# Rope on the raw projections, norm last, on-chip part copies: one fused attention and window-layer kernel

## The edit

- Rope: VectorE multiplies the raw projection in PSUM by the cos and sin tables (two products per q or k), without waiting for the norm; GpSimd then adds the two and multiplies the sum by the reciprocal norm in place. Before, VectorE normed PSUM into SBUF, VectorE did cos and GpSimd sine (one of 12 the other way), and GpSimd the sum (one of 12 on VectorE).
- "newton" stands close behind "log", ahead of the rope products.
- All "weights" products are GpSimd's (5 of 10 before); all PSUM copies "wT", "v", "ropeT" are ScalarE's (7 were VectorE's). The row bias at the end goes to GpSimd.
- The bf16 parts are copied within SBUF by one transfer a term; the columns of the main q and k weights are reordered on the way in. The copies through DRAM fall away.
- Main attention: query tile 1 leaves out key tile 0 in the maxima (2 units of 2 heads become 1 of 4, 256 keys to 128), and key tile 0 is seen only by queries from 256 on (4 units of 320 columns become 2 of 512). "pm" has 9 buffers instead of 8 shared by 11 units.
- Every PSUM bank is stated in ORDER (@), 7 banks for all, no separate pair for q and k.
- The first tile of x comes with the identity in the first transfer (128 KB), the other three (192 KB) after it; before, all x (256 KB) and the constants (192 KB) came ahead of the weights. The second layer's weights are issued after the main parts' copies. Rope tables are made in two pieces.

```diff
+FREE = {"xcopy": "D", "v": "A", "wT": "A", "pv": "A", "add": "P", "norm": "P", "weights": "P", "mcopy": "D",
+        "tables": "P", "mscale": "P", "rows": "P", "mqkv": "A", "ropeT": "A", "centre": "A"}
...
+        def norm(eng, st):
 
             _, n, w = st
+            b, hs = n % 2, slice(FH * w, FH * w + FH)
+            eng.wait_ge(s_rn, n + 1)
+            eng.wait_ge(*ready("sum", n, w))
+            eng.tensor_tensor(qk[:, b, hs, :], qk[:, b, hs, :],
+                              rn[:, b, hs].rearrange("p (h a) -> p h a", a=1).to_broadcast([P, FH, FD]), ALU.mult)\
+                .then_inc(made_by("qk", n, w), 1)
...
-                elif kind == "norm":
-                    _, n, w = st
-                    dve.wait_ge(s_rn, n + 1)
-                    dve.tensor_tensor(
-                        qkn[:, b, hs, :], bank(("qkv", n, w), 0).rearrange("p (h d) -> p h d", h=FH),
-                        rn[:, b, hs].rearrange("p (h a) -> p h a", a=1).to_broadcast([P, FH, FD]),
-                        ALU.mult).then_inc(s_qkn, 1)
-                elif kind == "cos":
+                elif kind == "rope":
                     _, n, w = st
...
+                    raw = bank(("qkv", n, w))
+                    wait_tables(dve, l, i)
+                    dve.wait_ge(s_sq, 2 * n + w + 1)
                     if n >= 2:
                         dve.wait_ge(done["ropeT"], 2 * n + w - 3)
-                    dve.tensor_tensor(qk[:, b, hs, :], qkn[:, b, hs, :],
+                    dve.tensor_tensor(qk[:, b, hs, :], raw.rearrange("p (h d) -> p h d", h=FH),
                                       rt[:, l, 2 * w, i:i + 1, :].to_broadcast([P, FH, FD]), ALU.mult)\
-                        .then_inc(s_rc, 1)
+                        .then_inc(s_rope[w], 1)
+                    if n >= 2:
+                        dve.wait_ge(*ready("sum", n - 2, w))
+                    dve.tensor_tensor(
+                        rs[:, b, hs, :].rearrange("p h (a d) -> p h a d", a=2),
+                        raw.rearrange("p (h a d) -> p h a d", h=FH, a=2)[:, :, ::-1, :],
+                        rt[:, l, 2 * w + 1, i:i + 1, :].rearrange("p h (a d) -> p h a d", a=2)
+                        .to_broadcast([P, FH, 2, FD // 2]), ALU.mult).then_inc(s_rope[w], 1)
...
-                        sp.dma_start((stq, stk)[w][MD * r_:MD * (r_ + 1), :, :], spill[w, p, :, :, c0:T])\
+                        sp.dma_start((stq, stk)[w][MD * r_:MD * (r_ + 1), :, :], part[:, w, p, c0:T])\
                             .then_inc(s_stk, 16)
...
-qkv 4 2, w2 0 1, newton 4, norm 4 0, norm 4 1, add 4 0*, cos 4 0, cos 4 1, sums 5, newton 5, mpv 0 0, log 4, v 4,
-norm 5 0, mexp 0 5, mexp 0 6, mexp 0 7, mexp 0 8, mexp 0 9, mexp 0 10, qkv 5 0, norm 5 1, qkv 5 1, add 4 1*,
-cos 5 0, add 5 0, ropeT 3 0, log 5, mpv 0 1, ropeT 3 1, cos 5 1, mexp 1 0, mcopy 0, mpv 0 2, mpv 0 3, mexp 1 1,
+newton 4, rope 4 0, rope 4 1, add 4 0, norm 4 0, mpv 0 0, v 4, mexp 0 5@5, mexp 0 6@0, mexp 0 7@3, mexp 0 8@2,
+qkv 5 0@4, qkv 5 1@5, sums 5, log 5, newton 5, add 4 1, norm 4 1, ropeT 3 0@0, rope 5 0, add 5 0, norm 5 0, mpv 0 1,
+ropeT 3 1@1, rope 5 1, mexp 1 0@3, mpv 0 2, mpv 0 3, mcopy 0, mexp 1 1@2, mexp 1 2@6, mexp 1 3@0, mexp 1 4@1,
```

More of the change, by code:

```diff
@@ L127, in first_query @@
 def first_query(J):
[L129 to L134, removed]
-ORDER = """
[L141 to L153, removed]
-qkv 4 2, w2 0 1, newton 4, norm 4 0, norm 4 1, add 4 0*, cos 4 0, cos 4 1, sums 5, newton 5, mpv 0 0, log 4, v 4,
@@ L160 @@
[L160 to L163, removed]
-"""
[L167 to L173, removed]
@@ L176 @@
-STARRED = order(only_starred=True)
-def starred(st):
-    return st in STARRED
+    return LATE if J == 0 else max(PAD, P * J)
+LATE = 2 * P
+NMU, NEU = 9, 9
+J_ORDER = [1, 0, 2, 3]
+UNITS_OF_J = {1: range(0, 4), 0: range(4, 6), 2: range(6, 8), 3: range(8, 9)}
+ORDER = """
+stats 0, xn 0, xT 0@0, stats 1, xn 1, clear, tables 0 0, tables 0 1, xcopy 0, qkv 0 0@1, qkv 0 1@2, sums 0, log 0,
+geo, newton 0, xT 1@3, xcopy 1, rope 0 0, qkv 0 2@4, rope 0 1, mqkv 0@5, v 0, mqkv 1@6, add 0 0, norm 0 0, add 0 1,
@@ new lines @@
+norm 0 1, qkv 1 0@0, qkv 1 1@3, sums 1, log 1, newton 1, rope 1 0, rope 1 1, mqkv 2@1, split 0, qkv 1 2@2,
+ropeT 0 0@4, ropeT 0 1@5, add 1 0, norm 1 0, add 1 1, norm 1 1, split 1, qkv 2 0@6, qkv 2 1@1, sums 2, log 2,
+score 0 1@0, newton 2, rope 2 0, rope 2 1, qkv 2 2@4, load 0, load 1, load 2, v 1, ropeT 1 0@5, ropeT 1 1@3,
+score 1 0@2, exp 0 1, weights 0 1, score 1 1@5, bias 0@6, v 2, add 2 0, norm 2 0, add 2 1, norm 2 1, wT 0 1@1,
+exp 1 0, fold 0, exp 1 1, weights 1 0, weights 1 1, ropeT 2 0@3, ropeT 2 1@0, pv 0@4, wT 1 0@6, mmax 0 0@1,
@@ new lines @@
+wT 1 1@2, score 2 0@5, exp 2 0, pv 1@3, mmax 0 1@0, mmax 0 2@4, score 2 1@6, weights 2 0, mmax 0 3@1, mmax 0 4@2,
+wo 0 0@0, exp 2 1, weights 2 1, mmax 0 5@5, mmax 0 6@4, centre 0 0@3, mmax 0 7@1, mmax 0 8@2, var 0 0@6, mmax 1 0@0,
+wT 2 0@5, wT 2 1@4, mmax 1 1@3, rstd 0 0@1, mmax 1 2@2, mmax 1 3@6, mmax 1 4@0, mmax 1 5@5, mlp 0 0 0@4,
+mlp 0 0 1@3, mlp 0 0 2@1, pv 2@2, mmax 1 6@6, mmax 1 7@0, mmax 1 8@5, w2 0 0@4, wo 0 1@3, tables 1 0, tables 1 1,
+qkv 3 0@1, centre 0 1@2, qkv 3 1@6, mmaxT@0, var 0 1@5, qkv 3 2@4, sums 3, log 3, rstd 0 1@3, v 3, newton 3,
@@ new lines @@
+rope 3 0, rope 3 1, bias 1@2, mlp 0 1 0@5, mlp 0 1 1@0, mlp 0 1 2@3, mexp 0 0@4, qkv 4 0@1, qkv 4 1@6, mexp 0 1@2,
+mexp 0 2@5, mexp 0 3@0, add 3 0, norm 3 0, mexp 0 4@3, add 3 1, norm 3 1, sums 4, log 4, qkv 4 2@4, w2 0 1@2,
+newton 4, rope 4 0, rope 4 1, add 4 0, norm 4 0, mpv 0 0, v 4, mexp 0 5@5, mexp 0 6@0, mexp 0 7@3, mexp 0 8@2,
+qkv 5 0@4, qkv 5 1@5, sums 5, log 5, newton 5, add 4 1, norm 4 1, ropeT 3 0@0, rope 5 0, add 5 0, norm 5 0, mpv 0 1,
+ropeT 3 1@1, rope 5 1, mexp 1 0@3, mpv 0 2, mpv 0 3, mcopy 0, mexp 1 1@2, mexp 1 2@6, mexp 1 3@0, mexp 1 4@1,
@@ new lines @@
+mexp 1 5@3, ropeT 4 0@4, ropeT 4 1@2, mexp 1 6@6, mexp 1 7@0, score 3 1@5, ropeT 5 0@1, score 4 0@3, mpv 1 0,
+exp 3 1, add 5 1, norm 5 1, ropeT 5 1@4, exp 4 0, weights 3 1, score 4 1@2, exp 4 1, score 5 0@6, weights 4 0,
+wT 3 1@0, weights 4 1, exp 5 0, score 5 1@1, qkv 5 2@5, exp 5 1, v 5, weights 5 0, weights 5 1, pv 3@4, wT 4 0@3,
+wT 4 1@2, fold 1, mpv 1 1, wT 5 0@0, mden 0@6, wT 5 1@1, pv 4@5, pv 5@4, wo 1 0@3, mexp 1 8@2, wo 1 1@0,
+centre 1 0@1, centre 1 1@6, var 1 0@5, mscale 0, mpv 1 2, var 1 1@4, mpv 1 3, mcopy 1, rstd 1 0@3, rstd 1 1@2,
@@ new lines, with parse @@
+mden 1@0, mlp 1 0 0@1, mlp 1 0 1@5, mlp 1 0 2@6, rows, outx 0@4, outx 1@3, mlp 1 1 0@2, mlp 1 1 1@0, mscale 1,
+out0 0, out0 1, mlp 1 1 2@1, out 0, out 1
+"""
+def parse(text):
+    steps, engine, bank = [], {}, {}
+    for words in text.replace("\n", " ").split(","):
+        words, _, b = words.strip().partition("@")
+        words, _, e = words.partition("/")
+        kind, *numbers = words.split()
+        st = (kind, *map(int, numbers))
+        steps.append(st)
+        if e:
+            engine[st] = e
+        if b:
+            bank[st] = int(b)
+    return steps, engine, bank
@@ L184 @@
+FREE = {"xcopy": "D", "v": "A", "wT": "A", "pv": "A", "add": "P", "norm": "P", "weights": "P", "mcopy": "D",
+        "tables": "P", "mscale": "P", "rows": "P", "mqkv": "A", "ropeT": "A", "centre": "A"}
 GATE = 256
 TAIL = ("wo", "centre", "var", "rstd", "mlp", "w2")
[L188 to L195, removed]
+FILLS = ("xT", "mqkv", "qkv", "ropeT", "score", "wT", "pv", "wo", "centre", "var", "rstd", "mlp", "w2", "outx", "bias",
+         "mmax", "mmaxT", "mexp", "mden")
@@ L196 @@
+BANKS = 7
+CENTRE, DEN = range(2)
 IDENTB, CAUS, CAUST, WIN1, WINE, WINF = range(6)
@@ L238, in constants, with build, by @@
     rope = rope[:, C0:].reshape(4, NTW, P, FD).transpose(2, 0, 1, 3)
[L239 to L245, removed]
-    for st in steps:
[L247 to L254, removed]
+    return np.eye(P, dtype=np.float32), f32.transpose(1, 0, 2), bf16_bits(m).transpose(1, 0, 2), rope, bf16_bits(stack_rows)
+def build(nc, x_first, x_rest, x_rows, Wqkv, wqkv, small, rope, layers, tail, consts, masks, stack_rows, out):
+    steps, engine_of, bank_of = parse(ORDER)
+    def by(st):
+        return engine_of.get(st, FREE.get(st[0]))
+    before, nth, count, last_in = {}, {}, {}, {}
+    for st in steps:
+        if st[0] in FILLS:
+            nth[st] = count.get(st[0], 0)
+            count[st[0]] = nth[st] + 1
+            before[st] = last_in.get(bank_of[st])
+            last_in[bank_of[st]] = st
+    value, made = {}, {}
+    for st in steps:
+        kind, key, n = {"add": "sum", "norm": "qk", "weights": "wn"}.get(st[0], st[0]), st[1:], 1
+        if kind not in ("xcopy", "v", "wT", "pv", "sum", "qk", "wn", "mcopy", "tables", "mscale", "ropeT", "mqkv", "centre"):
+            continue
+        if kind == "xcopy":
+            n = len(X_RUNS[st[1]])
+        elif kind == "tables":
+            n = 3
+        elif kind == "ropeT":
+            kind, key, n = ("kT", st[1:2], 1) if st[2] else ("qT", st[1:2], 2)
+        elif kind == "mqkv":
```

(179 more changed lines are left out.)

530 lines of the change are left out of this document (216 added, 314 removed).

## The computation

```python
x = L0_attn_x                                   # (4, 512, 128)
xn = _layernorm(x)
return x + attn(xn) + ffn(xn)
# attn: 8 heads of 16, causal, scores plus a bias made of the first 3 dims of q and k
# ffn: 2 layers on rows seen as (b, 512), 8 heads of 64:
h = shift_token(x); q, k, v = split(h @ wqkv)
q = l2norm(q) * qs; k = l2norm(k) * ksc
q = q*cos*scale + rotate_half(q)*sin*scale      # k: divided by scale
k = k*cos/scale + rotate_half(k)*sin/scale
x = x + local_attention(q, k, v) @ wo           # window 64, own window and the one before
h = layernorm(shift_token(x)) * lg + lb
a, g = split(h @ w1 + b1); x = x + (a * gelu(g)) @ w2 + b2
```

## Where the time went without the edit

| | before |
|---|---|
| median of 3 runs | 120.8 us (120.78 to 121.9) |
| span of the profiled execution, slowest core | 118.9 us |
| spans of the 8 cores | 117.1 to 118.9 us |
| TensorE busy | 96.8 us, 81% |
| VectorE busy | 91.9 us, 77% |
| ScalarE busy | 67.9 us, 57% |
| GpSimd busy | 55.8 us, 47% |
| VectorE busy at 30 to 40, 70 to 80, 80 to 90 us | 9.49, 9.80, 8.92 us of 10 |
| TensorE busy in the same stretches | 5.45, 9.02, 6.95 us of 10 |
| TensorE busy at 40 to 70 and at 90 to 110 us | 29.3 of 30 and 20.0 of 20 us |

### One profiled run, no edit

How to read it: one execution, slowest core, us unless ns; L and a number is a source line. 1 busy time by engine, 2 the same in 40 slices (tenths; PEclk the granted TensorE clock), 3 DMA queues, 4 the chain that set the end, 5 groups by cost and what they waited for, 6 DMA issues and landing times. The chain is left out here.

```text
span 118.9 us, 2381 instructions; the slowest of 8 cores (117.1 to 118.9 us)
## 1 busy us (share of the span) xinstructions
PE 96.8 (81%) x753; PEld 69.5 (58%) x753; DVE 91.9 (77%) x196; ACT 67.9 (57%) x193; POOL 55.8 (47%) x55
## 2 busy tenths in 40 slices
PE   0068389969365899899999999793969999999991
PEld 0033134545155898688874935541757768978991
DVE  0574988599999866999796999997996798237832
ACT  4004114695482976528507995983979986582420
POOL 4181537776769900357001098395753680221200
PEclk9999955899999599999999999999999999999999
DMA  2999998116297510000000100300000010000002
GB/s 79 205 247 297 325 317 285 47 33 152 57 199 143 135 41 0 6 0 0 0 0 6 45 8 0 77 19 0 0 0 3 0 47 3 0 6 0 0 0 55
DMA packets 5198, 8.43 MB, mean 71 GB/s; under 512 B 855, under 2 KB 3551, under 8 KB 5087
## 3 DMA queue, kind: packets, MB, share of 16 engines
q1 hardware_dynamic: 5187, 8.29, 26.5%
HBM read 6.37 MB, written 0.85 MB: 61 GB/s over the span
## 5 line engine op out<-in xcount | busy, mean ns | idle before, releaser
L1124 PE MATMUL ps<-Wf,xs 128*128 128x512 f32 x36 | 21.2, 699 | 2.3 <-DMA Wf<-in_wqkv 1.3
L551 POOL TENSOR_TENSOR rs<-qkn,rt 128x512 f32<-128x512 f32 x11 | 15.6, 1431 | 11.8 <-DVE qkn L990 11.8
L536 POOL TENSOR_TENSOR qk<-qk,rs 128x512 f32<-128x512 f32 x11 | 16.2, 1487 | 3.3 <-DVE qk L1003 2.7
L833 ACT ACTIVATE pw<-ps,wmx 128x128 f32<-128x128 f32 x40 | 14.1, 372 | 5.0 <-DVE wmx L1023 5.0
L1003 DVE TENSOR_TENSOR qk<-qkn,rt 128x512 f32<-128x512 f32 x12 | 14.8, 1256 | 0.0
L1086 DVE TENSOR_REDUCE mmx<-ps 128x1 f32<-128x512 f32 (+2 forms) x20 | 11.6, 629 | 1.6 <-PE ps L1124 1.6
L1124 PE MATMUL ps<-cb 128*128 128x128 bf16 (+2 forms) x58 | 12.4, 243 | 0.2 <-ACT pw L833 0.2
L818 ACT ACTIVATE sq<-ps 128x512 f32<-128x512 f32 x12 | 7.1, 599 | 9.6 <-PE ps L1124 9.6
L1124 PE MATMUL ps<-kT,bdq 128*128 128x128 f32 x80 | 10.6, 276 | 1.5 <-ACT kT L752 1.5
L1124 PEld LDWEIGHTS ps<-kT,bdq 128*128 128x128 f32 x80 | 10.4, 191 | 2.4 <-ACT bdq L812 1.9
L1124 PEld LDWEIGHTS ps<-Wf,xs 128*128 128x128 f32 x36 | 7.0, 221 | 7.6 <-issue 5.2
(11 more groups left out here) (116 smaller groups left out, 216.3 us busy)
## 6 DMA issues: line engine op xcount, KB each, us to landing
lay<-in_layers SPq DMA_DIRECT2D x2, 789.0 KB, 9.6
ve<-va SPq DMA_DIRECT2D x8, 128.0 KB, 2.9
Wf<-in_wqkv SPq DMA_DIRECT2D x3, 256.0 KB, 6.1
Wf<-in_wqkv SPq DMA_DIRECT2D x1, 768.0 KB, 10.0
stk<-spill SPq DMA_DIRECT2D x6, 128.0 KB, 4.1
stq<-spill SPq DMA_DIRECT2D x6, 96.0 KB, 3.5
rq<-in_rope SPq DMA_DIRECT2D x1, 512.0 KB, 7.9
spill<-part SPq DMA_DIRECT2D x3, 128.0 KB
```

What stands on the lines that cost most here:

```text
L536: eng.tensor_tensor(qk[:, b, hs, :], qk[:, b, hs, :], rs[:, b, hs, :], ALU.add).then_inc(s_qk[w], 1)
L551: eng.tensor_tensor(rs[:, b, hs, :].rearrange("p h (a d) -> p h a d", a=2), qkn[:, b, hs, :].rearrange("p h (a d) -> p h a d", a=2)[:, :, ...
L833: act.activation(pw[:, b, w, c, :], src[:, P * c:P * c + P], ACT.Exp, bias=wmx[:, b, k:k + 1], accum_out=wsum[:, b, k:k + 1])\
L1124: return pe.matmul(o, a, b, start=start, stop=stop)
```

## On the chip

Slower: a run takes 2.9% more time than it did.

The changed kernel took 124.3 us (median of 5 runs, 124.29 to 124.71), the kernel before 120.85 us beside it (5 runs, 120.78 to 121.9): a ratio of 1.029, 95% interval 1.025 to 1.034. It is slower by about 3.5 us. In some executions the cores of one die run a per cent or more longer at a lower granted clock; medians are over all runs and ratios over the runs without this, and as the profiled execution of the changed kernel has it slightly, both traces are read on core 5, on the less disturbed die: 117.2 us of span before, 120.5 us after.

The account below looks back on a forecast made before the run. It took TensorE's nearly wait-free work from about 86 us, and waits ahead of it behind a busy VectorE, as the bound: 120.8, less 3 (named waits), 1 (TensorE work), 0.5 (first tile), 0.5 (smaller waits), gives 115.8 us, range 112.0 to 119.8.

Parts of the forecast that it names:

- GpSimd ... gets the weights: GpSimd trades eleven sines for twelve norms at up to 1,487 ns each and takes the weight products; no time given.
- 3 us of 4.5 us of TensorE's waits: TensorE's named waits for other engines ahead of its nearly wait-free work from about 86 us: 3 us of 4.5 saved.
- 16.5 us forecast: VectorE: 24 rope products reading PSUM, each priced like the norm, replace norms and cos products of 22.5 us; 6 us less.
- 20 us forecast: VectorE's relief: 6 us from rope products, some 14 us from a sine, sum, weight products, PSUM copies and part of maxima.
- two of the three waits: TensorE waits of 1.49 and 1.86 us for ScalarE's key copies; the third, 1.10 us, for VectorE's last rope sum.
- TensorE's own work, 1 us less: Useless main-attention scores left out shorten TensorE's queue, in products with V and score matmuls, together 1 us.
- the first tile earlier: Start of the kernel: the earlier first tile of x saves about 0.5 us.
- the 5 us forecast: Whole kernel, 120.8 to 115.8 us: 3 us named waits, 1 us TensorE work, 0.5 us first tile, 0.5 us smaller waits.
- The strongest way to the other side: VectorE stalls for the logarithm, sum and norm pairs queue on GpSimd before transposes: 122.5 us; slower by over 1%: 0.09.

## Afterwards

### Why the prediction was wrong

- **The main cause.** The kernel is slower because five more weight products of the windowed attention went from VectorE, where they took 0.78 us each, to GpSimd, where they take 1.04 us, and three of them fell in a stretch, 34.8 to 44.7 us, where GpSimd became the path. With these five alone put back, the changed kernel took 120.55 us (ratio to the kernel before 1.000, 0.996 to 1.004) instead of 124.3 us (1.029, 1.025 to 1.034). With these five alone moved in the kernel before, it took 124.4 us (1.035, 1.029 to 1.042). The two runs bracket the effect from both sides, 2.9% and 3.5%.
- **Where it was lost.** From TensorE's bias product of the MLP to the first score product for the main attention's maxima, the changed kernel took 10.7 us on seven of eight cores, and 7.4 us on all eight with the five products back. Behind that the two kernels differ by little: the other two of the five products, near 98 us, cost about 0.2 us.
- **How 0.3 us a product became 3.5 us.** GpSimd works in the order of the list. The first weight product stands ahead of the sums and norms of tile 2, and waited for the exponentials and the reciprocal; GpSimd was idle 3.4 us before it, and the first sum started at 35.8 us instead of 32.5 us, where it starts with the weights back. Two more weight products stand behind GpSimd's scaling of an MLP weight, which takes 2.0 us. TensorE waited at four places for GpSimd, 4.7 us together, while VectorE was busy 2.3 us of the 10 from 40 to 50 us. The granted clock of core 5 was 0.65 in the mean of these 10 us (1.00 before, 0.81 with the weights back), and four transposes took 1.09 us instead of 0.63 us, at the lower of the two levels (1.2 instead of 2.4 GHz).
- **The failed step.** The prediction named the move ("GpSimd ... gets the weights") and gave it no time: its sum has no term for GpSimd and counts only what VectorE was rid of. It never laid the steps of GpSimd in order around 30 to 40 us, where the trace of the kernel before already had it 87% busy (8.69 us of 10), against 47% over the span.
- **Relief of VectorE taken for a gain.** The forecast counted 3 us of 4.5 us of TensorE's waits as won because VectorE would be free. The prices of the relief were right: 24 rope products of 683 and 679 ns, 16.3 us against 16.5 us forecast, and VectorE's busy time fell by 18.0 us, from 91.9 to 73.9 us, against 20 us forecast. But two of the three waits, 3.35 of the 4.5 us, were ended by a copy of ScalarE and not by VectorE. On core 5 these two fell only from 1.36 and 1.87 us to 0.66 and 1.27 us, the third was not there before either, and the 4.7 us of waits for GpSimd came on top. The second fell to 0.26 us once the copies, too, were back on VectorE.
- **ScalarE's seven copies.** The forecast noted that ScalarE gained seven copies and gave them no price. With the weights and these copies back on VectorE the kernel took 118.9 us (0.981, 0.973 to 0.988), against 1.000 with the weights alone: 1.9%, about 2.3 us, from copies of 0.6 to 0.7 us. That they cost this is shown. From the first exponential's product to the end, cores at full clock took 49.6 us with the copies on ScalarE and 47.8 to 48.0 us (seven of eight cores) with them on VectorE, 1.7 us less; a granted clock of 0.83 in place of 1.00 at 80 to 90 us, which five of the eight cores had in the first of these two runs and none in the second, cost 0.8 us more.
- **TensorE's own work, 1 us less, and the first tile earlier.** The terms that the forecast lists for TensorE, 0.15 us twice and about as much again, make 0.6 us and not 1 us; its busy time on core 5 was 97.4 us before and after, with half clock in both, and the saving cannot be read from it. The first projection did start earlier, at 6.3 instead of 7.7 us against 0.5 us forecast, and at the bias product the changed kernel was 2.1 us ahead. With the weights back it was 2.5 us ahead there, at 33.6 us, and level again 7.4 us later: transposes at 1.09 us and products with V at 1.12 us (0.69 us before) at half clock. The cores show what this clock costs. In the run with weights and copies back the granted clock of core 4 fell at 28 to 34 us (0.58 at 32 to 34 us) and was 1.00 from 34 us on, and this stretch took 4.4 us and the whole core 111.8 us; core 5 had 0.50 from 38 to 42 us, the stretch took 7.4 us and the core 115.1 us. This is a comparison of cores and not an experiment; what moves the half clock in time stays open. What all the other parts are worth together, with both moves undone, is 1.9%, or 2.3 us, of the 5 us forecast; it was not split further.
- **The strongest way to the other side named the wrong steps.** It put 122.5 us on the Newton step right behind the sums, with VectorE waiting for the logarithm at all six tiles, and on pairs of sum and norm at 1.5 us on GpSimd. VectorE's waits for what ScalarE makes of the logarithm came to 1.7 us on core 5, at three places. Sums and norms took 1.27 and 1.04 us. The norms of tile 2 on VectorE, with the weights left on GpSimd, gave 123.4 us (1.027) and 1.4 us less in the stretch before the first maxima product; with the weights back they gave nothing that can be told (0.998 against 1.000). With the rope of two tiles ahead of sums, logarithm and Newton step (weights back) the kernel took 126.0 us (1.046), since ScalarE stood 2.9 us at the logarithm; the Newton step's place alone was not tried.

The Trainium skill, "GPSIMD Engine Reference", section "Engine selection", sends elementwise work on a tile to VectorE and calls GpSimd about twice slower for two inputs. This trace shows a smaller ratio, 1.04 us against 0.78 us for the same weight product with VectorE's mean over busy and free stretches, and 0.69 us for VectorE undisturbed, and the measurement decides. The rate was in any case the lesser part; the place in GpSimd's queue was the greater.

### What to carry to other kernels

An engine at 47% busy over the span can be the path for 9 us: before work is moved to it, write down its steps in order around the place, with the time at which each one's input is ready, and see whether a step that waits for a late input stands ahead of one whose input is early. Work taken off an engine is a gain only where that engine releases the wait that ends last; 18 us less on VectorE brought no time here while GpSimd and ScalarE took its place on the path. In a change of many parts, try the cheap engine assignments on their own first: here two groups of them, the engine of five products and of seven copies, turned 2.9% slower into 1.9% faster.

### What the runs showed of the hardware

VectorE's tiny operations are stretched while GpSimd reads SBUF. The steps of 128x16 elements took 0.17 to 0.18 us with GpSimd idle and 0.84, 0.66 and 1.08 us beside one of its sums, one of its norms and its subtraction for a bf16 part (timeline of VectorE, core 5, with the weights back):

```profile
22.11 0.17 DVE L1025 TENSOR_SCALAR ssc<-ss 128x16 f32<-128x16 f32 x1
22.82 0.18 DVE L1031 TENSOR_TENSOR rna<-rn 128x16 f32<-128x16 f32 x1 [0.53 <-ACT rn L861]
23.03 0.18 DVE L1033 SCALAR_TENSOR_TENSOR rna<-rna,ssc 128x16 f32<-128x16 f32 x1
...
27.85 0.84 DVE L1025 TENSOR_SCALAR ssc<-ss 128x16 f32<-128x16 f32 x1
...
29.22 0.66 DVE L1031 TENSOR_TENSOR rna<-rn 128x16 f32<-128x16 f32 x1
29.91 1.08 DVE L1033 SCALAR_TENSOR_TENSOR rna<-rna,ssc 128x16 f32<-128x16 f32 x1
```

All three stretched steps are on this core's chain that ended last, 2.6 us in place of 0.5 us.

The rope products that read the projection from PSUM stayed at 0.68 us beside GpSimd, where the cos product from SBUF took 1.26 us in the mean before. The Trainium skill, "SBUF — State Buffer", section "Who interferes with whom", has it that a VectorE instruction with two SBUF inputs contends with a GpSimd instruction that reads SBUF, and one with at most one SBUF input, outside the two-port modes, does not. The Newton steps (two SBUF inputs, 0.66 and 1.08 us) agree with the first half and the rope products with the second. The step of 0.84 us has one SBUF input; whether it ran in a two-port mode no trace here shows.
